# First feed-forward in chunks of 1024 tokens, seven products on 512 columns, rotating weight operands and weight sums on GpSimd

**Profiler page.** One profiled execution on the slowest core, in us unless ns is written; L12 is line 12 of the kernel. 1 busy time (PEld: TensorE's weight loads), 2 busy tenths in 40 slices (PEclk: granted clock), 3 DMA queues, 4 the chain that ended last, 5 costly groups with the idle time before them and its releaser, 6 DMA issues.

```text
span 3041.1 us, 55680 instructions; the slowest of 8 cores (3016.7 to 3041.1 us)
## 1 busy us (share of the span) xinstructions
PE 2959.2 (97%) x21026; PEld 2074.7 (68%) x21060; DVE 1656.3 (54%) x2449; ACT 1190.4 (39%) x1871; POOL 324.8 (11%) x518
## 2 busy tenths in 40 slices
PE   5989999999999999999999999999999999999997
PEld 4879899998998647787877878774444444444443
DVE  3465566777777384135766764224445444545454
ACT  4445665554554465554544544331111111111111
POOL 0011111111111111110110111110000000000000
PEclk9999999999999999999999999999999999999999
DMA  8889998887887795655677573248333333333331
GB/s 273 266 248 279 279 282 249 276 243 218 252 272 205 247 307 175 178 162 152 182 195 186 178 189 110 67 144 274 112 108 115 123 105 108 120 124 99 108 118 70
DMA packets 295497, 562.61 MB, mean 185 GB/s; under 512 B 141760, under 2 KB 187968, under 8 KB 281152
## 3 DMA queue, kind: packets, MB, share of 16 engines
q1 hardware_dynamic: 259360, 399.64, 45.9%
q0 software_dynamic: 35872, 159.40, 14.6%
HBM read 372.85 MB, written 154.66 MB: 173 GB/s over the span
## 4 chain that ended last, share of the span: by engine, by line
PE 87%; DMA 5%; DVE 2%; issue 2%; ACT 2%; SPq 1%; POOL 0%; DVEq 0%; ACTq 0%; POOLq 0%
PE psA L922 24%; PE psB L1004 15%; PE psA L1004 15%; PE psA L988 11%; PE psB L988 11%; PE psA L961 7%; PE psB L961 3%; DMA slab<-wfc 2%; PE psB L947 2%; DMA pc<-h_s 1%; DMA xr<-W 1%; SPq L829 1%; DVE st L1015 0%; DVE st L1067 0%; SPq L774 0%
## 5 line engine op out<-in xcount | busy, mean ns | idle before, releaser
L922 PE MATMUL psA<-xnT,wt 128*128 128x256 bf16 x8192 | 918.6, 274 | 8.5 <-DVE wt L1044 3.4
L922 PEld LDWEIGHTS psA<-xnT,wt 128*128 128x128 bf16 x8192 | 805.2, 98 | 105.3 <-issue 10.2
L1004 PE MATMUL psA<-w,hs 128*128 128x512 fp8e4 x1600 | 353.1, 380 | 5.2 <-DVE hs L1229 5.2
L1004 PE MATMUL psB<-w,hs 128*128 128x512 fp8e4 x1600 | 351.2, 379 | 0.0
L1059 DVE TENSOR_TENSOR_SCAN hTr<-gt,hTr 128x256 f32<-128x256 f32 x246 | 181.3, 742 | 269.4 <-ACT hTr L1350 268.4
L1004 PEld LDWEIGHTS psA<-w,hs 128*128 128x128 bf16 x1600 | 157.0, 98 | 195.6 <-issue 8.1
L1004 PEld LDWEIGHTS psB<-w,hs 128*128 128x128 bf16 x1600 | 156.6, 98 | 188.8
L961 PE MATMUL psA<-xn1T,wq 128*128 128x512 bf16 x1067 | 235.1, 379 | 3.0 <-ACT zb L1423 1.9
L1345 ACT ACTIVATE gt<-psA,bT_sb 128x256 f32<-128x256 f32 x256 | 120.0, 469 | 256.8 <-PE psA L922 244.7
L1368 ACT ACTIVATE slab<-slab 128x1024 f32<-128x1024 f32 x160 | 168.5, 1053 | 108.5 <-DMA slab<-wfc 86.0
L988 PE MATMUL psA<-xn1T,wq 128*128 128x256 bf16 x1792 | 206.2, 273 | 1.3 <-ACT zb L1402 0.9
(11 more groups left out here) (110 smaller groups left out, 3270.0 us busy)
## 6 DMA issues: line engine op xcount, KB each, us to landing
slab<-wfc SPq DMA_DIRECT2D x160, 512.0 KB, 6.7
slab<-wpj SPq DMA_DIRECT2D x160, 512.0 KB, 4.8
pc<-h_s SPq DMA_DIRECT2D x64, 640.0 KB, 5.1
h_s<-hst_b POOLq DMA_DIRECT2D x140, 256.0 KB, 3.3
xr<-x POOLq DMA_DIRECT2D x32, 1024.0 KB, 8.8
x_s<-xr POOLq DMA_DIRECT2D x32, 1024.0 KB, 8.4
xb<-x_s SPq DMA_DIRECT2D x64, 512.0 KB, 4.7
out<-xb POOLq DMA_DIRECT2D x62, 512.0 KB, 3.2
```

The costliest lines, as they stand in the source:

```text
L922: mm = e.matmul(bank[:, role * CHA:(role + 1) * CHA], wt[:, j, role, ct * P:(ct + 1) * P], xnT[k % 2][:, ct, :], start=(ct == 0), stop=(ct ...
L1004: mm = e.matmul(bank, rows[:, ht, :], w7[m, c][:, ht, :], start=(ht == 0), stop=(ht == HH - 1))
```

**Starting point.**

- median of 3 executions: 3039.52 us (3037.94 to 3338.9)
- the profiled execution: 3042.7 us, span of its slowest core 3041.1 us
- spans of the 8 cores: 3016.7 to 3041.1 us
- PE busy: 2959.2 us, 97% of the span
- DVE busy: 1656.3 us, 54%
- ACT busy: 1190.4 us, 39%
- POOL busy: 324.8 us, 11%
- granted TensorE clock, means of the cores: 0.991 to 0.996
- DMA: 562.61 MB, 185 GB/s on average
- chain that ended last: PE 87%, DMA 5%, DVE 2%, issue 2%, ACT 2%

**Task.**

```python
def attn(x, W, b):                       # x: tokens x 2048, W: 4096 x 2048
    gates, values = split(einsum('btc,dc->btd', x, W) + b, 2)
    return associative_scan(h[t] = sigmoid(gates)[t] * h[t-1] + tanh(values)[t])

def ternarize(w):                        # value: +a, 0 or -a, a = mean |w|, threshold 0.7 a
    ...
def ffn(x, w_fc, w_proj):                # w_fc: 5120 x 2048, w_proj: 2048 x 5120
    h = square(relu(x @ ternarize(w_fc).T))
    return h @ ternarize(w_proj).T

x = x + layernorm(attn(layernorm(x), W, b))
x = x + layernorm(ffn(layernorm(x), w_fc, w_proj))
```

**Modification.** Chunks of the first feed-forward are 1024 tokens, four in all. In the first, groups 0 to 3 (8 hidden tiles) are plain and the other 16 groups go by seven products; in the other three all 20 groups do. A product of a group is 8 matmuls on 512 columns, each reading four runs of 128 columns of the operand. The seven weight operands of a group lie together in one of eleven places, and nine groups are loaded again from HBM in each later chunk. GpSimd makes four sums per group in the first chunk and stores them to HBM for groups 4 to 19. The activation sums go to three buffers of their own and one is made in place. The halves of the weights of the second feed-forward load from the start of the last chunk on, as places come free. The DMA scratch is set to 4096.

```diff
-CHF = 512
+CHF = 1024
...
-NS = 16
 NZ = 7
+NPL = 2
+NSL = 11
...
+WR_NEXT = (
+    {2: (11, 12), 3: (13, 14), 4: (15, 16), 5: (17, 18), 6: (19,)},
+    {9: (12, 10), 8: (11, 8), 7: (9, 6), 6: (7, 4), 5: (5,)},
...
+WX_MADE = {2: (8, 9), 3: (10, 11), 4: (12, 13), 5: (14, 15), 6: (16, 17), 7: (18, 19), 8: (0, 1), 9: (2, 3)}
...
-    for ht in range(HT):
-        if ht < NP:
-            back_slot(NA - 1, ht)
...
-        if 17 <= ht < 17 + NS:
-            do("wx_make", ht - 17)
-        if ht >= 30:
-            do("wx_place", ht - 30)
-        prep_two(0.9)
-        fc(0, ht)
...
+    for c in (1, 2):
+        for i in range(NPL):
+            for r in (1, 2):
+                for t in range(2):
+                    back_slot(NA - 1, n)
+                    if n < 5:
+                        wr_in(0, 5 + n)
+                    prep_two(0.95)
+                    if n in (8, 9, 10, 13):
+                        wx_make({8: 4, 9: 5, 10: 6, 13: 7}[n])
+                    if n in (14, 15):
+                        do("t_make", 0, {14: 5, 15: 6}[n])
+                    fc(c, i, r, t)
...
+    for q in range(NF):
         end = q == NF - 1
         if end:
             drain(PREP2)
...
+            for m, c in ((3, 0), (3, 1), (1, 0), (1, 1), (5, 0)):
+                do("w7_in", m, c)
+        order = list(range(NPL, HH // 2)) if not q else list(range(HH // 2))[::1 - 2 * (q % 2)]
+        for i in order:
...
+            for m in seven(q, i):
+                if not end:
+                    prep_two(0.95 if phase[0] == "abs" else 0.74)
...
+                if not end and 1 <= at <= 4 and m in (2, 3):
+                    do("x3_in", q + 1, 2 * (at - 1) + (m == 3))
+                if not q and i in WX_MADE:
+                    if m == 5:
+                        wx_make(WX_MADE[i][0])
+                    elif m == 4:
+                        wx_make(WX_MADE[i][1])
+            for g in WR_NEXT[q].get(i, ()):
+                wr_in(q, g)
...
-    nc = bass.Bass("TRN2", target_bir_lowering=False)
+    nc = bass.Bass("TRN2", target_bir_lowering=False, dynamic_dma_scratch_size=4096)
...
                     elif what == "seven":
...
-                        out = bank.rearrange("p (a s b) -> p a s b", a=2, s=2)
-                        for s in range(2):
-                            for ct in range(K2):
-                                mm = e.matmul(out[:, :, s, :], fc_weight(g + s, m, ct), operand(q, m)[:, ct, :], start=(m in (1, 2, 5) and s == 0 and ct == 0),
-                                              stop=(ct == K2 - 1), skip_group_check=True)
+                        out = bank.rearrange("p (a b) -> p a b", a=TF // 2)
+                        for ct in range(K2):
+                            mm = e.matmul(out, wr_piece(q, g, OPERAND_OF[m])[:, ct * P:(ct + 1) * P],
+                                          operand(q, m)[:, :, ct, :], start=(m in (1, 2, 5) and ct == 0),
+                                          stop=(ct == K2 - 1), skip_group_check=True)
...
+                    elif what == "wx_make":
+                        g, = at
+                        p.wait_ge(d_wr[w.wr[g, 0]], 16 * w.wr_load[g, 0])
+                        if g < 2 * NPL:
+                            p.wait_ge(s_fc, w("fc", g + HH, 2))
+                        first = 4 * (w("wx_make", g) - 1)
+                        one, two, four, o21, s1_, s2_, s4_ = (wr_piece(0, g, i) for i in range(7))
+                        e.tensor_tensor(out=s1_, in0=o21, in1=four, op=ALU.add, saturate=False).then_inc(s_wx_make, 1)
+                        p.wait_ge(s_wx_make, first + 1)
+                        e.tensor_tensor(out=s2_, in0=s1_, in1=one, op=ALU.subtract,
+                                        saturate=False).then_inc(s_wx_make, 1)
+                        e.tensor_tensor(out=o21, in0=one, in1=o21, op=ALU.subtract,
+                                        saturate=False).then_inc(s_wx_make, 1)
+                        p.wait_ge(s_wx_make, first + 2)
+                        e.tensor_tensor(out=s4_, in0=two, in1=s2_, op=ALU.subtract,
+                                        saturate=False).then_inc(s_wx_make, 1)
```

More of the change, by code:

```diff
@@ L91 @@
 )
+WR_SLOT = (
+    {**{g: g for g in range(11)}, 11: 5, 12: 4, 13: 7, 14: 6, 15: 9, 16: 8, 17: 10, 18: 5, 19: 4},
[3 rows of a table added]
+)
+WR_NEXT = (
[4 rows of a table added]
+)
+WX_MADE = {2: (8, 9), 3: (10, 11), 4: (12, 13), 5: (14, 15), 6: (16, 17), 7: (18, 19), 8: (0, 1), 9: (2, 3)}
+PIECE = {(1, 1): 0, (1, 2): 1, (2, 2): 2, (2, 1): 3}
+OPERAND_OF = {1: 0, 2: 1, 4: 2, 7: 3, 5: 4, 6: 5, 3: 6}
+XSUM_AT = {5: 1, 6: 2, 7: 3, 4: 4}
 SEVEN = (
@@ L117, in plan, with take_bank @@
     do, mark = w.do, w.mark
-    ring, size = [0], [4]
+    free = collections.deque(range(4))
     last = {}
     w.bank, w.bank_before = {}, {}
-    def take_bank(*u):
-        n = ring[0] % size[0]
-        ring[0] += 1
+    def take_bank(*u, held=False):
+        n = free.popleft()
         w.bank[u], w.bank_before[u] = n, last.get(n)
         last[n] = u
+        if not held:
+            free.append(n)
     def rows():
@@ L264, in take_hst, with fc, seven @@
         return i
[L266 to L276, removed]
+    def fc(c, i, r, s):
+        ht = 2 * i + s + HH * (r - 1)
+        take_bank("fc", ht, c)
+        take_z("fc", ht, c)
+        if c == 1 and s == 0:
+            take_hst("fc", i, r)
+        mark("fin", "fc", ht, c)
+        do("fc", ht, c)
+        if c == 2 and s:
+            do("h_store", "fc", 0, i, r)
+    def seven(q, i):
         for m, chain, put, add, end in SEVEN:
-            for g in groups:
+            for g in (2 * i, 2 * i + 1):
                 if m in (1, 2, 5):
-                    take_bank("seven", q, g, chain)
+                    take_bank("seven", q, g, chain, held=True)
                 if put:
@@ L285, in seven @@
                     mark("add", q, g, add)
-                if m in (2, 7):
-                    take_hst("seven", q, g, end[0])
+                if m in (2, 7) and g % 2 == 0:
+                    take_hst("seven", q, i, end[0])
                 if end:
@@ L292, in seven, with wr_in, wr_used, wx_make @@
                 do("seven", q, g, m)
-                if m in (3, 4):
-                    do("h_store", "seven", q, g, end[0])
-                yield m
+                if m == LAST_OF[chain]:
+                    free.append(w.bank["seven", q, g, chain])
+                if m in (3, 4) and g % 2:
+                    do("h_store", "seven", q, i, end[0])
+            yield m
     def chunk_stored(q):
         w.stored[q] = {i: w.count["hst%d" % i] for i in range(NST)}
+    w.wr, w.wr_before, wr_last = {}, {}, {}
+    w.wr_load = {}
+    def wr_in(q, g):
+        i = WR_SLOT[q][g]
+        mark("wr%d" % i, q, g)
+        w.wr[g, q], w.wr_before[q, g] = i, wr_last.get(i)
+        w.wr_load[g, q] = w.count["wr%d" % i]
+        do("wr_in", q, g)
+    def wr_used(q, g):
+        if (g, q) not in w.wr:
+            w.wr[g, q], w.wr_load[g, q] = w.wr[g, q - 1], w.wr_load[g, q - 1]
+        wr_last[w.wr[g, q]] = (q, g)
+    def wx_make(g):
+        do("wx_make", g)
+        if g >= 2 * NPL:
+            do("wr_store", g)
     w.slot, w.slot_after, slot_free = {}, {}, []
@@ L441, in plan @@
             if end:
-                if j == 4:
-                    for tt in range(TF):
-                        do("x3_in", 0, tt)
+                if j in (2, 3, 4, 5, 7, 8, 9, 10):
+                    do("x3_in", 0, (2, 3, 4, 5, 7, 8, 9, 10).index(j))
+                if j in (6, 11, 12, 13, 14):
+                    wr_in(0, (6, 11, 12, 13, 14).index(j))
             elif j in (0, 2, 3, 8, 10, 11):
@@ L474, in prep_two @@
             step(PREP2)
-    for ht in range(HT):
-        if ht < NP:
-            back_slot(NA - 1, ht)
[L479 to L482, removed]
-        if 17 <= ht < 17 + NS:
-            do("wx_make", ht - 17)
-        if ht >= 30:
-            do("wx_place", ht - 30)
-        prep_two(0.9)
-        fc(0, ht)
[L489 to L494, removed]
+    n = 0
+    for c in (1, 2):
[11 more added lines that the diff above has]
+                    fc(c, i, r, t)
+                    back_late(NA - 1, n)
+                    n += 1
+    for i in range(NPL):
+        for g in (2 * i, 2 * i + 1):
+            wr_used(0, g)
+    free.extend(range(4, 8))
+    wr_in(0, 10)
+    for q in range(NF):
         end = q == NF - 1
@@ L497, in plan @@
             drain(PREP2)
[L498 to L523, removed]
-        chunk_stored(q)
[L527 to L531, removed]
+            for m, c in ((3, 0), (3, 1), (1, 0), (1, 1), (5, 0)):
+                do("w7_in", m, c)
@@ new lines, in plan @@
+        order = list(range(NPL, HH // 2)) if not q else list(range(HH // 2))[::1 - 2 * (q % 2)]
+        for i in order:
+            for g in (2 * i, 2 * i + 1):
+                wr_used(q, g)
+            for m in seven(q, i):
+                if not end:
```

(165 more changed lines are left out.)

240 lines of the change are left out of this document (82 added, 158 removed), and 5 rows, old and new, of tables (WR_NEXT, WR_SLOT).

**Predicted.** The prediction took TensorE to bound the kernel where the change acts. It summed 3039.5 - 50 (TensorE's work) - 4 (hand-over) + 8 (late sums, stores, operand hand-overs) = 2993.5 us, predicting 2993 us, range 2968 to 3022.

**Outcome.** Change in run time: +1.6%.

The changed kernel is slower: 1.0155 times the kernel before, 95% interval 1.0127 to 1.0182, about 47 us. Executions in which the cores of a die showed a lower clock, here two of four (the median of all four is 3234.36 us), are left out of every ratio; the others, and a die whose clock did not fall, are called undisturbed. The undisturbed executions took 3089.05 and 3091.97 us, against 3037.94 to 3045.84 before.

A forecast was written before the change was run, and what follows sets the result against it.

The forecast's parts named there:

- TensorE's work: First feed-forward: 4672 units of 512 columns fall to 4512 (34 us), former pairs run faster (16 us); -50 us.
- The hand-over to the second feed-forward: Gap ahead of the second feed-forward may shrink, most of its weights loading during the last chunk; -4 us.
- VectorE and ScalarE do the same per product, 4% denser: First feed-forward: work of these two engines per product stays the same, 4% denser; no us term of its own.
- keeps up until a sum costs 3.0 us: Weight sums moved to GpSimd, four per group: it keeps up within TensorE's 12.0 us per group, until 2.5 times VectorE's time.
- Late sums, stores and operand hand-overs: Allowance for delays from late sums, stores and operand hand-overs; +8 us.
- strongest adverse case: GpSimd at four times VectorE's time: 19.5 us of sums per group, 90 us cost, about 3085 us; slower by over 2%: 0.06.

The follow-up runs named there:

- the best kernel: Changed kernel with the preparation at the old kernel's pace and the weight sums on VectorE instead of GpSimd; 2998.33 us in one undisturbed execution, no ratio.

**Why the prediction was wrong.**

The change puts the first feed-forward into chunks of 1024 tokens with products on 512 columns, and was forecast to bring the kernel from 3039.5 to 2993 us. It came out at 1.0155 times the kernel before (interval 1.0127 to 1.0182), 47 us slower. The main cause: ScalarE empties TensorE's banks (a bank holds the result of one product) and also works on the raw weights of the second feed-forward, in one order. These come in slabs of 512 KB through three buffers, once for their mean size and once to be made ternary. In the changed kernel this preparation is packed more densely, and the loads that feed it stand in SyncE's queue behind waits for GpSimd's weight sums and behind transposing loads. Late slabs made late banks: TensorE waited 87.5 us in the stage, and the granted clock was 0.91, 0.97 and 0.97 in its first three chunks. With the pace of the preparation put back and the sums on VectorE, and little else altered (five weight loads start later in the last chunk), TensorE waited 15.2 us, and the one undisturbed execution took 2998.33 us, 36 us less than the kernel before.

- **TensorE's work, forecast as -50 us: right.** 4512 matmuls were forecast at 215 ns. The last chunk, with no preparation beside it, took 241 us for its 1120, which is 215 ns each, though each matmul now reads four runs of 128 columns. With the pace put back and the sums on VectorE the first feed-forward ran from 1021.2 to 2017.2 us, 996 us, where the kernel before took 1027.9 us on core 3 of its profile.
- **The hand-over to the second feed-forward, forecast as -4 us: right in kind, too small.** TensorE's wait there (5.2 us on the slowest core of the kernel before, 3.4 us on core 3) is gone, and from the start of the second feed-forward to the end core 3 took 979.8 us instead of 990.3.
- **"VectorE and ScalarE do the same per product, 4% denser": the step that failed first.** That held for the emptying of banks, and left out the preparation, whose rate the diff sets in the same lines. The old loop took 0.38 slabs on six of seven products and three in the eight plain tiles of a chunk, the new one 0.74 on every pair of products: one slab per 4.7 us instead of 5.9, and in the first pass one per 3.6 instead of 4.7. With three buffers, 14 us instead of 18 pass from one use of a buffer to its next, and in the first pass 11 instead of 14. The old pace in the changed kernel gave back 36 us (1.0038 times the kernel before); the new pace in the kernel before cost 23 us (1.0075, interval 1.0051 to 1.0099).
- **GpSimd, "keeps up until a sum costs 3.0 us": the rate was right, the conclusion was not.** A sum took 2.1 to 2.5 us, 9.0 us for the four of a group against 12.0 us of TensorE's products, and TensorE never waited for one. But SyncE did, 90.9 us in the first chunk, with the stores of these sums, and the slab loads stood behind. Making the sums on VectorE gave back 41 us (1.0021 times the kernel before). Issuing the stores from GpSimd alone took SyncE's wait away: the first chunk was 28 us shorter in its profile, and the median of the eight cores' spans fell by 23 us, while the slowest core gained nothing clear of noise (1.0134, interval 1.0112 to 1.0155). So the wait in SyncE's queue is a good part of what the sums on GpSimd cost, and not all. What the rest is was not separated. One candidate is that VectorE slows beside GpSimd: its squaring operation, both of whose inputs lie in SBUF, took 1231 ns on average from 1080 to 1270 us against 692 ns with the sums on VectorE. In the changed kernel ScalarE waited for VectorE only 2.2 us in that stretch, so there it cost little. By the Trainium skill (GPSIMD Engine Reference, section Key points) GpSimd shares its SBUF interfaces with VectorE, and instructions of VectorE with two SBUF inputs contend; the trace agrees, as VectorE's addition with one PSUM input stayed at 684 ns.
- **Transposing loads: their time in SyncE's queue was not in the prediction at all.** The old kernel issued its four per chunk in a row where little preparation ran, and each held the queue for 3.6 us (median); the new one strings eight per chunk between slab loads, each holding it for 6.1 us. As plain copies, which leave out the transposition, they gave back about 11 us alone (1.0120, whose interval overlaps that of the changed kernel a little). Together with the moved sum stores it was 38 us, more than the two alone (about 6 and 11; by that median 49 against 23 and 15). Three buffers may have slack for one such hold of the queue and not for two; that was not tried.
- **"Late sums, stores and operand hand-overs", +8 us: mis-sized.** All that came on top of the counted matmuls, for which the sum had only this term, was some 119 us in the first three chunks. The two main parts, 41 us (sums) and 36 us (pace), were taken out singly and add to 77; both together gave 83 us (47 above the kernel before to 36 below it), by one execution.

The forecast's range and its strongest adverse case both looked for GpSimd to be late for TensorE. That case said about 3085 us, close to the 3089 us measured, but by luck: it wanted 19.5 us of sums per group, and they took 9.0. The path ran round by SyncE and ScalarE: GpSimd, SyncE's queue, slab, ScalarE, bank. What stays open is what the best kernel's first three chunks still take over their count (206 + 250 + 246 against 675 us: 27 us), where no single wait of TensorE is over 3.7 us. The weights that are loaded again in each chunk and the smaller DMA scratch were in every changed kernel and were never taken out; they can be a part of these 27 us. A slab load landed 4.8 us after its issue (median) in the kernel before, 6.0 us in the changed one and still 5.6 us in the best; whether these loads are slowed by the added traffic was not tried apart.

**What to carry to other kernels.**

When a change rewrites the loop that interleaves side work, work out the side work's rate in us per item before and after, against the slack that its buffers give; a rate "per step" means nothing once the step has changed. Follow every wait to all that stands behind it in the same queue: an engine that keeps up on average can still hold the queue of another that feeds a third. And an engine that has the room (VectorE, 31% busy from 1200 to 1300 us in the changed kernel) was the better place for the sums, at 1.22 us each, than an idle one that took 2.1 to 2.5 us: it gave back 41 us.

**What the runs showed of the hardware.**

- A transposing load of 512 KB from HBM held SyncE's queue for 1.8 to 11.8 us, median 6.1, in the changed kernel and for 1.3 to 7.7 us, median 3.6, in the kernel before; a plain load of the same bytes 0.49 us.
- An fp8 sum of 128x1024 took GpSimd 2.0 us at best (means 2.1 to 2.5) and VectorE 1.22 us. The Trainium skill (GPSIMD Engine Reference, section Engine selection) puts elementwise work with two inputs at about twice VectorE's time on GpSimd; 1.7 to 2.0 times here agrees roughly.
- While GpSimd made sums, VectorE's operations on two SBUF inputs took longer. The groups of the changed kernel and of the one with the sums on VectorE, both from 1080 to 1270 us:
```profile
L1268 DVE SCALAR_TENSOR_TENSOR hst<-zb 128x512 bf16<-128x512 f32 x22 | 27.1, 1231 | 3.1 <-DVE zb L1259 1.9
```
```profile
L1284 DVE SCALAR_TENSOR_TENSOR hst<-zb 128x512 bf16<-128x512 f32 x29 | 20.1, 692 | 4.1 <-DVE zb L1275 2.6
```
- A moving operand in four runs of 128 columns cost nothing: 465 matmuls of 512 columns in 100 us (1900 to 2000 us, clock 1.00), as many as in 100 us of the second feed-forward, whose moving operand is one run.
